# Three quarters of the down product, then both sets of transposes, then the last quarter

**Profiler page.** How to read it: one execution, slowest core, us unless ns; L and a number is a source line. 1 busy time by engine, 2 the same in 40 slices (tenths; PEclk the granted TensorE clock), 3 DMA queues, 4 the chain that set the end, 5 groups by cost and what they waited for, 6 DMA issues and landing times.

```text
span 514.9 us, 6922 instructions
## 1 busy us (share of the span) xinstructions
PE 473.0 (92%) x2308; PEld 387.9 (75%) x2308; DVE 385.6 (75%) x627; ACT 311.7 (61%) x480; POOL 121.0 (23%) x151
## 2 busy tenths in 40 slices
PE   7856899699989999999989998999899999999965
PEld 4324578478888888788878888888788888789755
DVE  5777655659896798679777988688867976785585
ACT  3779313399338944687448843893478545961592
POOL 1042630222422052206111412214220621100000
PEclk9986999999999999999999999999999999999977
DMA  8600000000001000100001000100010000000101
GB/s 240 220 1 0 1 0 1 0 2 1 0 2 42 0 2 0 43 0 0 0 0 41 0 0 0 41 0 0 0 41 0 0 0 22 18 1 1 42 0 41
DMA packets 7859, 10.34 MB, mean 20 GB/s; under 512 B 735, under 2 KB 6946, under 8 KB 7842
## 3 DMA queue, kind: packets, MB, share of 16 engines
q1 hardware_dynamic: 7842, 10.12, 6.0%
HBM read 5.93 MB, written 4.19 MB: 20 GB/s over the span
## 4 chain that ended last, share of the span: by engine, by line
PE 68%; DVE 14%; ACT 9%; issue 5%; POOL 3%; DMA 1%; POOLq 0%; DVEq 0%; SPq 0%; ACTq 0%
PE bank L499 37%; PE bank L515 16%; PE bank L526 5%; PE bank L492 3%; DVE st L948 2%; POOL rstd L405 2%; PE bank L448 2%; DVE arena L983 2%; PE bank L453 2%; ACT arena L802 2%; PE bank L627 1%; DVE wf_lo L903 1%; DVE arena L1014 1%; DVE arena L943 1%; DVE bank L937 1%
## 5 line engine op out<-in xcount | busy, mean ns | idle before, releaser
L515 PE MATMUL bank<-wout,sw 128*128 128x256 f32 x384 | 85.5, 379 | 0.0
L499 PE MATMUL bank<-xt_a_hi,wgu_hi 128*128 128x512 f32 x192 | 77.7, 405 | 2.6 <-DVE arena L993 1.3
L515 PEld LDWEIGHTS bank<-wout,sw 128*128 128x128 f32 x384 | 72.3, 190 | 9.8
L499 PE MATMUL bank<-xt_a_lo,wgu_hi 128*128 128x512 f32 x192 | 74.8, 390 | 0.0
L499 PE MATMUL bank<-xt_a_hi,wgu_lo 128*128 128x512 f32 x192 | 74.8, 390 | 0.0
L917 DVE TENSOR_TENSOR arena<-arena 128x1024 f32<-128x1024 f32 x32 | 44.0, 1374 | 29.8 <-ACT arena L693 29.8
L802 ACT ACTIVATE arena<-bank,vecs 128x512 int16<-128x512 f32 x64 | 42.6, 679 | 38.7 <-PE bank L499 38.7
L526 PE MATMUL bank<-wf_hi,ffn 128*128 128x256 f32 x224 | 54.4, 283 | 0.0
L756 ACT ACTIVATE arena<-bank 128x512 f32<-128x512 f32 x48 | 28.9, 601 | 41.2 <-PE bank L499 39.3
L526 PE MATMUL bank<-wf_lo,ffn 128*128 128x256 f32 x224 | 53.6, 279 | 0.0
L499 PE MATMUL bank<-xt_b_hi,wf_hi 128*128 128x512 f32 x128 | 52.5, 410 | 0.7
(11 more groups left out here) (122 smaller groups left out, 905.6 us busy)
## 6 DMA issues: line engine op xcount, KB each, us to landing
out<-arena SPq DMA_DIRECT2D x7, 512.0 KB, 3.0
arena<-f_w SPq DMA_DIRECT2D x2, 1024.0 KB, 12.9
arena<-w_gu SPq DMA_DIRECT2D x1, 1536.0 KB, 8.2
arena<-w_gvd SPq DMA_DIRECT2D x1, 768.0 KB, 4.8
arena<-w_out SPq DMA_DIRECT2D x1, 768.0 KB, 9.9
out<-arena SPq DMA_DIRECT2D x2, 256.0 KB, 2.2
arena<-ids SPq DMA_DIRECT2D x2, 128.0 KB, 3.4
arena<-w_sine SPq DMA_DIRECT2D x1, 192.0 KB, 3.6
```

The lines of the kernel that those rows point to most:

```text
L499: mm = pe.matmul(dst, lhs, rhs, start=n == 0, stop=n == len(terms) - 1)
L515: mm = pe.matmul(dst, sw[:, a, rows_], wout[0][:, f, :], start=f == 0 and t % 2 == 0, stop=f == FS - 1 and t % 2 == 1, skip_group_check=True)
```

**Starting point.**

| what | value |
|---|---|
| median of three runs | 516.71 us |
| the profiled execution, time | 516.68 us |
| the profiled execution, span | 514.9 us |
| TensorE (PE) busy | 473.0 us, 92% of the span |
| VectorE (DVE) busy | 385.6 us, 75% |
| ScalarE (ACT) busy | 311.7 us, 61% |
| GpSimd (POOL) busy | 121.0 us, 23% |
| granted TensorE clock, mean | 0.974 |
| share of the chain that ended last | PE 68%, DVE 14%, ACT 9%, issue 5%, POOL 3%, DMA 1% |

**Computes.**

```python
h = tok(x)                                    # 16 bits -> 3 sine layers of 64 -> 256 columns
h = h + attn(layernorm(h))
h = h + ffn(layernorm(h))

def attn(x):                                  # the cut middle block
    xn = rmsnorm(x) ; g, v, d = xn @ Wg.T + bg, xn @ Wv.T + bv, xn @ Wd.T + bd
    a = 0.001 + 0.998 * sigmoid(d)
    x = x + scan(h = a * h + sigmoid(g) * tanh(v))      # along each row of 1024 tokens, from 0
    xn = rmsnorm(x)
    return x + (silu(xn @ W_gate.T) * (xn @ W_up.T)) @ W_out.T     # 768 wide

def ffn(x):                                   # 1024 wide
    y = quantize(piecewise_gelu(quantize(x @ w1 + b1)))
    return quantize(y @ w2 + b2)              # multiples of 1/256
```

**Change tried.** In iterations 2 to 7 TensorE now does quarters 0, 1 and 2 of the down product, then the transposes of `to_columns(xn, t4_mm)`, then the scan's transposes, then quarter 3, and then the eight blocks of the first feed-forward product without an interruption. The scan's transposes no longer stand behind the wait for `t4_hi` and `t4_lo`. They go to the `rowb` banks instead of the `trb` banks. VectorE computes `x2` ahead of both halves of `final`, and ScalarE takes its squares of `x2` ahead of the first block's eviction. A warm-up matmul of iteration 0 goes to another bank.

```diff
--- before.py
+++ after.py
@@ -597,45 +597,39 @@
                     last_down(i)
                 elif active(first, 2):
                     wait(pe, ffn_rdy, i - 2, FP)
-                    down(i, first, 0)
-                    down(i, first, 1)
-                    if first == NCH:
-                        down(i, first, 2)
+                    for t in range(NT - 1):
+                        down(i, first, t)
                 if first == 1:
                     wait(pe, h3_rdy, i - 1, 2)
                     keep_warm(rowb[1], WARM[2], sines3[:, 0])
                 if active(first, 1):
                     wait(pe, xn3_rdy, i - 1, 1)
                     to_columns(xn, t4_mm)
-                if first == NCH:
-                    down(i, first, 3)
-                elif active(first, 2) and first < NCH:
-                    down(i, first, 2)
                 if first == 1:
                     keep_warm(rowb[1], WARM[3], sines3[:, 0])
+                if active(first, 0):
+                    wait(pe, scan_rdy, i, KD)
+                    for half in range(2):
+                        for t in (2 * half, 2 * half + 1):
+                            for k in range(KD):
+                                mm = pe.transpose(rowb[half][:, (t % 2 * KD + k) * P:(t % 2 * KD + k + 1) * P],
+                                                  gate_t[:, k, t * P:(t + 1) * P], ident[:])
+                        mm.then_inc(t2_mm[0], 1)
+                if first == 0:
+                    keep_warm(trb[1], WARM[4], sines3[:, 0])
+                if active(first, 2) and first <= NCH:
+                    down(i, first, 3)
                 if active(first, 1):
                     wait(pe, t4_hi, i - 1, KD)
                     wait(pe, t4_lo, i - 1, KD)
                     if first == 1:
                         pe.wait_ge(s_wlo_v, 2 * KD + 1)
                         pe.wait_ge(s_wlo_p, 1)
-                if active(first, 0):
-                    wait(pe, scan_rdy, i, KD)
-                    for half in range(2):
-                        for t in (2 * half, 2 * half + 1):
-                            for k in range(KD):
-                                mm = pe.transpose(trb[half][:, (t % 2 * KD + k) * P:(t % 2 * KD + k + 1) * P],
-                                                  gate_t[:, k, t * P:(t + 1) * P], ident[:])
-                        mm.then_inc(t2_mm[0], 1)
-                if first == 0:
-                    keep_warm(rowb[1], WARM[4], sines3[:, 0])
                 for b in range(FF):
                     if active(first, 1):
                         use = FF10 + b
                         bank_free(pe, i, first, use)
                         product(mmb[use % 4][:], wf1, slice(b * P, (b + 1) * P), xtb).then_inc(f1_mm[0], 1)
-                    if b == 1 and active(first, 2) and first < NCH:
-                        down(i, first, 3)
                     if b == FF - 2 and active(first, 0):
                         wait(pe, xn2_rdy, i, 1)
                         to_columns(xn, t3_mm)
@@ -794,18 +788,18 @@
                     act.wait_ge(s_wlo_p, 1)
                 if active(first, 1):
                     hi_parts(i - 1, t4_mm, xtb, t4_hi)
+                if active(first, 0):
+                    wait(act, x2_rdy, i, 2)
+                    for t in range(NT):
+                        ins = nc.scalar.activation(rowb[t // 2][:, t % 2 * D:(t % 2 + 1) * D], x2[:, t], ACT.Square,
+                                                   accum_out=ss[:, t:t + 1])
+                    ins.then_inc(sq_rdy[0], 1)
                 for b in range(FF):
                     if active(first, 1):
                         c = i - 1
                         src = mmb[(FF10 + b) % 4][:]
                         wait(act, f1_mm, c, b + 1)
                         nc.scalar.activation(num[:, b], src, ACT.Identity, bias=f1_b[:, b:b + 1]).then_inc(num_rdy[0], 1)
-                    if b == 0 and active(first, 0):
-                        wait(act, x2_rdy, i, 2)
-                        for t in range(NT):
-                            ins = nc.scalar.activation(trb[t // 2][:, t % 2 * D:(t % 2 + 1) * D], x2[:, t], ACT.Square,
-                                                       accum_out=ss[:, t:t + 1])
-                        ins.then_inc(sq_rdy[0], 1)
                     if active(first, 1) and (b == 2 or first == NCH and b in (4, 6)):
                         if b == FF - 2:
                             ffn_values(i - 1, 0)
@@ -1048,18 +1042,17 @@
                     V.tensor_copy(carry[:], gate_t[:, :, CH - 1]).then_inc(carry_rdy[0], 1)
                 if active(first, 1):
                     lo_parts(i - 1, t4_hi, xtb, t4_lo)
-                if active(first, 2):
-                    final(i - 2, parity, 0, down_bank[0])
                 if active(first, 0):
                     for half in range(2):
                         v = slice(2 * half, 2 * half + 2)
                         flat = lambda a: a[:, v].rearrange("p t d -> p (t d)")
                         wait(dve, t2_mm, i, half + 1)
                         wait(dve, x_rdy, i, 1)
-                        V.scalar_tensor_tensor(out=flat(x2), in0=trb[half][:], scalar=0.5, in1=flat(x), op0=ALU.mult,
+                        V.scalar_tensor_tensor(out=flat(x2), in0=rowb[half][:], scalar=0.5, in1=flat(x), op0=ALU.mult,
                                                op1=ALU.add).then_inc(x2_rdy[0], 1)
                 if active(first, 2):
-                    final(i - 2, parity, 1, down_bank[1])
+                    for half in range(2):
+                        final(i - 2, parity, half, down_bank[half])
                 if active(first, 0):
                     wait(dve, r2_rdy, i, 1)
                     if active(first, 1):
```

**Forecast.** TensorE, busy 92% of the span, was taken to bound the kernel. About 1.2 us saved in each of six iterations and up to 1 us in iteration 1, some 7.5 us together, gave 509.2 us (506.5 to 513.5, 8 in 10).

**After the run.** The kernel now needs 2.3% less time.

The changed kernel took 504.33 us (median of 4 runs, 503.04 to 504.92) against 516.15 us for the kernel before (median of 4, 514.36 to 516.78). The ratio is 0.9772, with a 95% interval of 0.9746 to 0.9797: faster by 11.8 us.

What follows compares the result with a forecast made beforehand.

Steps and rivals of the forecast that it cites:

- the two idle times ahead of the blocks: TensorE before the first transposes (0.73 us) and the scan's (0.62 us): about 1.2 us saved in each of six iterations.
- a new wait of 0.4 to 0.5 us for the scans: After the change, eight transposes end near 205.9; the scan's transposes then idle until the scans end at 206.28.
- the wait without a named releaser: Scan's transposes start at 207.56 after idling 0.62 us; taken to wait for the low parts, which end at 207.47.
- Before, the same work was done at 208.4 + 1.9 = 210.3: TensorE's work through quarter 3: done at 210.3 before, near 209.1 after, so about 1.2 us saved per iteration.
- whether the banks would hold later on: Next product's blocks: finals done by 211.6, third block needs its bank at 211.9, fourth at 213.3; banks should hold.
- up to 1 us: Iteration 1: scan's transposes stop waiting for the low parts, saving up to 1 us.
- there is room: ScalarE, while the finals and next product's blocks run: claimed to have room too; no size given.
- The way to the other side: Finals come late behind x2; blocks 2 and 3 wait some 1.7 us in six iterations: near 519.5 us; slower: 0.05.

Runs made afterwards that it cites:

- run 42: Not a follow-up run: "run" is a verb here; in the changed kernel's iteration 3, blocks 0 to 6 execute 42 matmuls in 9.79 us.

**Why the prediction was wrong in size and right in direction.**

**The main cause.** Of the measured 11.8 us, 10.4 come from six iterations that are 1.74 us shorter each. TensorE lost time on waits for one chain of VectorE (third norm, scans, low parts) and on one bank, and the new order puts matmuls that are independent of both there. With quarter 3 of the down product put back between the blocks of the first feed-forward product and all else as changed, an iteration lasts 54.59 instead of 53.49 us; the kernel before has 55.23. So of the 1.74 us an iteration, 1.10 depend on quarter 3 standing between the scan's transposes and block 0. It covers VectorE's low parts there and no longer interrupts the blocks. What is left, 0.64 us, is about what the release of the scan's transposes from the wait for the low parts saved alone: 0.68 us an iteration, 511.47 instead of 515.93 us. Moving quarter 2 ahead of the first set of transposes gained nothing alone (516.26 us). An order that leaves the scan's transposes behind the low parts and puts quarter 3 ahead of them was not tried, so it is not shown that quarter 3's gain needs the release. An estimate from the rows of the run with quarter 2 early: the first set starts 5.66 us after quarter 0, the set takes 0.85 and quarter 3 1.90 us, which ends at 8.4 us, when the low parts are just done (the scan's transposes started 8.3 to 8.4 us after quarter 0 there), and block 0 would start at 9.2 us instead of the changed kernel's 9.75; x2 would come later.

**Right: the two idle times ahead of the blocks.** TensorE's first set of transposes had waited 0.73 us for the third norm, and the scan's 0.62 us for the low parts. About 1.2 us an iteration was forecast from them, as the difference of where VectorE's chain ends and where TensorE's work ends, with a new wait of 0.4 to 0.5 us for the scans. The traces show 1.26 us, and the scan's transposes starting 1.25 to 1.38 us behind the first set, 0.85 of which is that set's own time. That the wait without a named releaser was for the low parts was read from two times that lay 0.09 us apart; with quarter 2 moved ahead alone, the profile named them, with an idle time of 1.62 us, and the kernel stayed at 516.26 us. Adding up the two idle times as if each had its own price would have given 5 us for that move.

**The step that failed: "Before, the same work was done at 208.4 + 1.9 = 210.3".** This took quarter 3 between blocks 1 and 2 to cost its 1.9 us and no more, and so took the blocks to be as long after the change as before. They became 0.47 us shorter in each of six iterations, 2.8 us in all, and the sum had nothing for it. In the kernel before, TensorE around block 0 and around the start of block 3 (the row at 214.32 is the last matmul of block 2), and the last rows of the chain through that wait:

```profile
208.38 0.48 PE L499 MATMUL bank<-xt_b_hi,wf_hi 128*128 128x512 f32 x1
208.70 0.40 PE L499 MATMUL bank<-xt_b_hi,wf_lo 128*128 128x512 f32 x1
...
214.32 0.40 PE L499 MATMUL bank<-xt_b_lo,wf_hi 128*128 128x512 f32 x1
214.83 0.50 PE L499 MATMUL bank<-xt_b_hi,wf_hi 128*128 128x512 f32 x1
215.17 0.39 PE L499 MATMUL bank<-xt_b_hi,wf_lo 128*128 128x512 f32 x1
```

```profile
214.09 0.70 DVE arena L943
...
214.83 5.86 PE bank L499 x24
```

Block 3 writes the bank that the second half of final reads, and that half (0.71 + 0.70 us) can't start until quarter 3 ends; block 2 alone (1.40 us) doesn't cover it. So block 3 starts 0.51 us behind its predecessor where 0.23 is usual, at final's end, and its second matmul 0.34 us behind that: 0.39 us in excess, 2.3 us in six iterations. The other 0.09 us, 0.5 us in six, is at block 0, whose second matmul came 0.32 us behind the first when it stood behind the scan's transposes, and comes 0.23 us behind it now that it stands behind quarter 3. With quarter 3 put back between the blocks, all else as changed, both return (0.52 and 0.33 us at block 3, 0.33 us at block 0) and the blocks take 10.28 us again instead of 9.80. The forecast had quarter 3 and final's first operation behind it in hand, since the chain of the kernel before left quarter 3 for VectorE's final, and used it only to ask whether the banks would hold later on, not what they cost before.

**The smaller terms.** For iteration 1 "up to 1 us" was forecast, of which the sum held 0.3; the traces show 1.4 us. 0.83 of it lies between the first set of transposes and the first block, and 0.55 between the embedding and the next gate product, where the idle time behind ScalarE went from 0.89 to 0.34 us. That second part comes with the squares: with them late the interval is 2.77 us, in the kernel before 2.78, and with them early 2.2 us, whichever order VectorE has. So of the 4.3 us that the saving of 7.5 us fell short of 11.8 us, 2.8 are the blocks (quarter 3 between them, and block 0 behind the transposes), 1.1 iteration 1, and 0.4 the 1.26 instead of 1.2 us in six iterations. Another 0.55 us of the miss is the base: 516.7 us was the median of three runs of before, and it is 516.15 us with the fourth.

**What the forecast did not see, though it went well: the squares.** Of ScalarE it said only that there is room. Once TensorE had become faster, the squares' new place was what kept the gain: with the squares of x2 behind block 0's eviction again the kernel took 507.77 us, 0.45 us more in each iteration, because the low parts for the next gate product end 1.44 us later in the iteration and the gate product waits. In the kernel before, with the same late squares, no repeated iteration waited there (1.54 us from the embedding's start to the gate product's): the low parts ended 1.13 us before the gate product started, and TensorE took 2.4 us longer from block 0 to the embedding. VectorE's new order, with x2 ahead of both halves of final, is worth nothing that can be measured (503.75 us with the first half of final back in front).

**The way to the other side did not come about.** It was that VectorE's final, now behind x2, ends late and the blocks wait for banks. In iteration 3 both halves of final have ended at 207.14 us, and block 3, which needs the bank of the second, starts only at 209.04, so no block waits; blocks 0 to 6 run 42 matmuls in 9.79 us.

**What to carry to other kernels.**

When an engine idles several times behind one chain of another engine, price the end of the chain and not the idle times: covering the first only moves the wait to the second. Independent work is worth most directly ahead of the last consumer of that chain. Work whose result sits in a bank that the next product needs back two blocks later has a cost of its own when it stands between the blocks: here 0.39 us on top of quarter 3's 1.9 us. After TensorE gains, look again at which engine had the least to spare at the next hand-over: here moving four short operations on ScalarE kept 0.9 us of spare time that was otherwise turned into a wait.

**What the runs showed of the hardware.**

TensorE's clock could fall in one execution of a kernel and not in the next at the same place: in iteration 1, behind an idle 2.75 us, it was 1.00 in the profiled executions of the kernel before, of the changed one and of three others, and 0.67 over 5.1 us in those of three others (1.00 at their start and end, 0.50, the lower level, between). One of the three, the changed kernel with the squares late, has the very TensorE program of the changed kernel, and there it cost 1.2 us (5.13 against 3.92 us).

The first matmul of a product can be followed late: where the 128x512 matmuls of the blocks start 0.23 us apart, the second start lies 0.33 to 0.34 us behind the first where block 3 has waited for its bank. The wait is not the only such place. With no idle time ahead, it is 0.32 us for a block behind a set of transposes (block 0 of the kernel before, the last block of both kernels), 0.43 us for the gate product behind the embedding (0.33 us where that product had waited for its low parts), and 0.23 us for block 0 behind quarter 3. What sets it is not shown.

VectorE's subtraction with two inputs in SBUF took 1.22 us alone and longer when GpSimd's addition (L416) was running as it started: 2.04 us in the trace of before, from 217.46 to 219.50, with the addition from 215.91 to 218.42, and 1.88 us with the squares late, ending at 217.32, with the addition ending at 216.24. Both ended 1.08 us after GpSimd's. The changed order moved this meeting to a small int16 operation on VectorE (L909 in the changed kernel) that otherwise takes 0.42 us; there it took 1.79 us, from 209.82 to 211.61, with the addition running to 211.31. It has time to spare, since VectorE then idles 0.78 us for ScalarE, and the group of 32 subtractions fell from 44.0 to 39.0 us:

```profile
L911 DVE TENSOR_TENSOR arena<-arena 128x1024 f32<-128x1024 f32 x32 | 39.0, 1220 | 27.1 <-ACT arena L687 27.1
```

The Trainium skill states the like in SBUF — State Buffer, section "SBUF: two separate sides": a VectorE operation with two SBUF inputs and a GpSimd operation that reads SBUF share a pair of ports, which the one that starts first holds for its whole instruction. The traces agree: at both places the addition had started first, and the subtraction ended 1.08 us after it, 0.14 us less than its own 1.22 us. Whether this meeting alone (0.65 of the 1.44 us) makes the gate product wait when the squares are late was not tried.
